# Middle pass: mask rows and third image turned by DMA in place of TensorE, the parts of the third image made before the turn

## The diff under test

TensorE no longer turns the thresholded mask and the normalised third image. The mask goes to rows by two DMA transposes per tile, issued first in SyncE's slot. The third image is normalised into a block order with a strided read, split into float16 high (ScalarE) and low parts (VectorE) while still in rows, and both parts are turned by a DMA transpose each, once the preceding convolution is through. High and low parts move forward in the slots of ScalarE and VectorE, and some of ScalarE's work changes its place around them. The weights are written over the variances, and the PSUM banks that the turns used are left to convolution and mask turn.

```diff
-        x3hat = sb("p2_x3hat", [P, FEAT])
+        x3hat = sb("p2_x3hat", [P, W, CH])
...
-        weight = sb("p2_weight", [P, 4, UNIT])
...
+        over_rows = sb("p2_over_rows", [P, C, 2, P], F16)
+        x3_hi, x3_lo = sb("p2_x3_hi", [P, W, CH], F16), sb("p2_x3_lo", [P, W, CH], F16)
...
+        def part_of(rows, g):
+
+            return rows[:, :, CH // GROUPS * g:CH // GROUPS * g + CH // GROUPS]
...
             def slot(t):
                 f = t + 3
                 g = t + 4
+                if exists(t - 1, tiles):
+                    sp.wait_ge(over_done, t.times(2))
+                    sp.sem_inc(turn_clear, 1)
+                    need(sp, x3_done, t.times(2, -2))
+                    sp.sem_inc(turn_clear, 1)
+                    for o in range(2):
+                        sp.dma_start_transpose(out=over_rows[:, :, o, :], in_=flat(over[:, o])).then_inc(over_in, 16)
...
                     sp.dma_start(x3_d[t.times(1, -1)], x3[:]).then_inc(x3_stored, 16)
+                    sp.wait_ge(x3_lo_done, t.times(4))
+                    sp.sem_inc(turn_clear, 1)
+                    need(sp, conv_done, t.times(4, -4))
+                    sp.sem_inc(turn_clear, 1)
+                    for out, rows in ((x3T_hi, x3_hi), (x3T_lo, x3_lo)):
+                        sp.dma_start_transpose(out=out[:], in_=rows[:].rearrange("p w k -> p (w k)")).then_inc(x3T_in, 16)
...
-                if n >= 2 and exists(t + 1, tiles):
-                    pe.wait_ge(mask_in, t.times(4, n + 5))
-                elif n >= 2 and exists(t - 1, tiles):
-                    pe.wait_ge(x3_done, t.times(2, n - 3))
-
+                if n >= 2 and exists(t + 3, tiles):
+                    pe.wait_ge(mask_in, t.times(4, n + 13))
+                elif n < 2 and exists(t + 2, tiles):
+                    pe.wait_ge(mask_in, t.times(4, n + 9))
+                elif exists(t - 1, tiles):
+                    pe.wait_ge(y3_done, t.times(4, n - 3))
+                if n == 0:
+                    pe.wait_ge(x3T_in, t.times(32, 32))
                 steps = list(conv_steps(n))
                 for i, (w_in, j0, j1) in enumerate(steps):
-                    if w_in % 4 == 0 or i == 0:
-                        pe.wait_ge(x3_lo_done, t.times(4, max(n, w_in // 4) - 7))
...
             def slot(t):
-                cur, nxt, prv, old = (exists(t + k, tiles) for k in (0, 1, -1, -2))
+                cur, nxt, old = (exists(t + k, tiles) for k in (0, 1, -2))
                 if cur:
                     unit(t, 0, 0, 0)
                     unit(t, 0, 0, 1)
                 if old:
-                    conv(t, 0)
-                    conv(t, 1)
-                if prv:
-
-                    for j in range(2):
-                        if old:
-                            pe.wait_ge(x3_lo_done, t.times(4, j - 5))
-
-                        pe.wait_ge(over_done, t.times(2, j - 1))
-                        for k in range(8):
-                            last = nc.tensor.transpose(rows_ps[j][:, P * k:P * k + P], over[:, k % 2, CG * j + k // 2, :], ident16)
-                        last.then_inc(tr_over, 1)
+                    conv(t - 2, 0)
+                    conv(t - 2, 1)
                 if cur:
                     unit(t, 0, 1, 0)
                     unit(t, 0, 1, 1)
@@ -940,10 +948,10 @@
 
                     pe.wait_ge(xhat_done, t.times(1, 2))
                     for j in range(4):
-                        if j >= 2 and prv:
-                            pe.wait_ge(x3_done, t.times(2, j - 3))
-                        elif old:
+                        if old and j < 2:
                             pe.wait_ge(y3_done, t.times(4, j - 7))
+                        elif exists(t - 3, tiles):
+                            pe.wait_ge(y3_done, t.times(4, j - 11))
                         else:
                             need(pe, mask_in, t.times(4, j + 1))
                         cg, half = j // 2, j % 2
@@ -955,20 +963,8 @@
                     unit(t, 1, 0, 0)
                     unit(t, 1, 0, 1)
                 if old:
-                    conv(t, 2)
-                    conv(t, 3)
-                if prv:
-
-                    pe.wait_ge(x3hat_done, t.times(1))
-                    for j in range(4):
-                        if old and (j >= 2 or not nxt):
-                            pe.wait_ge(y3_done, t.times(4, j - 7))
-                        elif nxt:
-                            pe.wait_ge(mask_in, t.times(4, j + 5))
-
-                        for k in range(4):
-                            last = nc.tensor.transpose(ps[j][:, P * k:P * k + P], blocks_of(x3hat[:])[:, :, 4 * j + k], ident)
-                        last.then_inc(tr_x3, 1)
+                    conv(t - 2, 2)
+                    conv(t - 2, 3)
...
-                act.activation(weight[:, u % 4, :], var[:, u % 4, :], ACT.Exp, scale=-10.0).then_inc(weight_done, 1)
+                act.activation(var[:, u % 4, :], var[:, u % 4, :], ACT.Exp, scale=-10.0).then_inc(weight_done, 1)
...
+            def normalise_x3(t, half):
+                need(act, x3_lo_done, t.times(4))
+                act.wait_ge(rooted[1], t.times(1, 1))
+                for g in (2 * half, 2 * half + 1):
+                    act.activation(part_of(x3hat, g), group(x3[:], g).rearrange("p (k w) -> p w k", w=W), ACT.Identity,
+                                   bias=shift[1][:, g:g + 1], scale=rstd[1][:, g:g + 1]).then_inc(x3hat_done, 1)
+
+            def high_x3(t):
+                need(act, x3T_in, t.times(32))
+                need(act, x3_lo_done, t.times(4))
+                for g in range(GROUPS):
+                    act.wait_ge(x3hat_done, t.times(4, g + 1))
+                    act.activation(part_of(x3_hi, g), part_of(x3hat, g), ACT.Copy).then_inc(x3_hi_done, 1)
...
                 if prv:
-                    need(act, tr_x3, t.times(4, -4))
-                    normalise(t - 1, 1, x3hat[:], x3[:], x3hat_done)
+                    normalise_x3(t - 1, 0)
                 if cur:
                     fsquare(t, 1, 0, 0)
+                if prv:
+                    normalise_x3(t - 1, 1)
+                if cur:
+                    square(t, 1, 1)
+                    fsquare(t, 1, 0, 1)
+                if prv:
+                    high_x3(t - 1)
                 if old:
                     copy_y3(t - 2, 2)
                     copy_y3(t - 2, 3)
                 if cur:
-                    square(t, 1, 1)
-                    fsquare(t, 1, 0, 1)
+                    weigh(t, 1, 0, 0)
+                    fsquare(t, 1, 1, 0)
+                    weigh(t, 1, 0, 1)
...
-                if prv:
-                    for j in range(4):
-                        act.wait_ge(tr_x3, t.times(4, j - 3))
-                        act.activation(x3T_hi[:, 4 * j:4 * j + 4, :], ps[j][:].rearrange("p (k b) -> p k b", k=4),
-                                       ACT.Copy).then_inc(x3_hi_done, 1)
...
+            def x3_low(t, g):
+                dve.wait_ge(x3_hi_done, t.times(4, g + 1))
+                need(dve, x3T_in, t.times(32))
+                dve.tensor_tensor(part_of(x3_lo, g), part_of(x3hat, g), part_of(x3_hi, g), ALU.subtract).then_inc(x3_lo_done, 1)
...
+                    dve.wait_ge(over_in, t.times(32))
                     for j in range(2):
-                        dve.wait_ge(tr_over, t.times(2, j - 1))
-                        dve.tensor_tensor(x3[:, 1024 * j:1024 * j + 1024], rows_ps[j],
-                                          xs[:, (t - 1).place(4), 1024 * j:1024 * j + 1024], ALU.add).then_inc(x3_done, 1)
+                        at = slice(FEAT // 2 * j, FEAT // 2 * j + FEAT // 2)
+                        dve.tensor_tensor(x3[:, at], over_rows[:].rearrange("p c o b -> p (c o b)")[:, at],
+                                          xs[:, (t - 1).place(4), at], ALU.add).then_inc(x3_done, 1)
...
                 if cur:
                     differences(t, 1, 0, 1)
+                if prv:
+                    for j in range(4):
+                        x3_low(t - 1, j)
                 if cur:
                     differences(t, 1, 1, 0)
                     weighted(t, 1, 0, 0)
                     weighted(t, 1, 0, 1)
                     threshold(t, 0)
                     differences(t, 1, 1, 1)
-                if prv:
-                    for j in range(4):
-                        x3_low(t - 1, j)
```

More of the change, by code:

```diff
@@ L757, in pass_2 @@
         ps = banks("a") + banks("b")
-        ps = ps[2:] + ps[:2]
-        rows_ps = [bank[:].bitcast(F16) for bank in ps[2:]]
         x_in = [sem(f"p2_x_in{i}") for i in range(4)]
@@ L777, in pass_2 @@
         over_done = sem("p2_over")
-        tr_over = sem("p2_tr_over")
+        over_in, turn_clear = sem("p2_over_in"), sem("p2_turn_clear")
         x3_done = sem("p2_x3_done")
         x3hat_done = sem("p2_x3hat_done")
-        tr_x3, x3_hi_done, x3_lo_done = sem("p2_tr_x3"), sem("p2_x3_hi"), sem("p2_x3_lo")
```

(48 more changed lines are left out.)

## The program it belongs to

```python
x = x + tt_matvec([core0, core1, core2], _gn(x)) + bias     # layer 0
x = x + relu(batch_norm(conv3x3(_gn(x)) + b))               # layer 1
x = x + edge_mask(_gn(x))                                   # layer 2
x = x + relu(batch_norm(conv3x3(_gn(x)) + b))               # layer 3

def edge_mask(x):                                           # layer 2
    mask = clip(x, 0, 1)
    for _ in range(2):
        filtered = blur7x7(mask)
        var = max(blur7x7(mask * mask) - filtered ** 2, 0)
        w = exp(-10 * var)
        mask = w * filtered + (1 - w) * mask
    return mask > 0.5
```

## Baseline

| what | value |
|---|---|
| profiled execution, its own time | 6383.04 us |
| its span in the profile | 6381.2 us |
| PE busy | 5740.4 us (90%) |
| DVE busy | 3528.0 us (55%) |
| ACT busy | 2658.0 us (42%) |
| POOL busy | 2030.0 us (32%) |
| DMA queue q1, packets' time as share of 16 engines' span | 40.7% |
| one tile of the middle pass, 4505.80 to 4545.20: PE / DVE / ACT / POOL busy | 39.40 / 32.72 / 28.10 / 12.80 us of 39.40 |
| TensorE clock granted in that tile | 1.00 |

### One profiled run, no edit

How to read it: one execution, slowest core, us unless ns; L and a number is a source line. 1 busy time by engine, 2 the same in 40 slices (tenths; PEclk the granted TensorE clock), 3 DMA queues, 4 the chain that set the end, 5 groups by cost and what they waited for, 6 DMA issues and landing times. The chain is left out here.

```text
span 6381.2 us, 86337 instructions
## 1 busy us (share of the span) xinstructions
PE 5740.4 (90%) x28328; PEld 3036.1 (48%) x28328; DVE 3528.0 (55%) x7485; ACT 2658.0 (42%) x4163; POOL 2030.0 (32%) x2127
## 2 busy tenths in 40 slices
PE   7999999999999999999959999999999999997000
PEld 4454444544454444544435555555555555554000
DVE  5333333333333333333338888888888888886333
ACT  3111111111111111111127777777777777774777
POOL 2343333333333333333323333333333333331000
PEclk9999999999999999999979999999999999998555
DMA  2444444443444434443432333333333333321999
GB/s 55 100 106 119 107 99 103 115 114 100 99 107 119 106 100 103 116 113 100 100 117 96 109 106 108 110 106 106 106 106 106 106 106 106 106 94 78 419 425 404
DMA packets 658451, 813.03 MB, mean 127 GB/s; under 512 B 575480, under 2 KB 575736, under 8 KB 576120
## 3 DMA queue, kind: packets, MB, share of 16 engines
q1 hardware_dynamic: 658176, 809.32, 40.7%
HBM read 338.38 MB, written 336.59 MB: 106 GB/s over the span
## 5 line engine op out<-in xcount | busy, mean ns | idle before, releaser
L557 PE MATMUL p_tt<-tt_hi,p_xT_hi 128*128 128x512 f16 x4096 | 1553.5, 379 | 25.6 <-DMA p_xT_lo<-p_x_lo 19.7
L557 PE MATMUL p_tt<-tt_lo,p_xT_hi 128*128 128x512 f16 x4096 | 1553.4, 379 | 0.0
L557 PE MATMUL p_tt<-tt_hi,p_xT_lo 128*128 128x512 f16 x4096 | 1553.3, 379 | 0.0
L646 DVE SCALAR_TENSOR_TENSOR p_x<-p_tt,p_x 128x512 f32<-128x512 f32 x256 | 177.1, 692 | 1477.5 <-PE p_tt L557 1477.5
L590 ACT ACTIVATE p_x_hi<-p_hat 128x512 f16<-128x512 f32 x256 | 161.6, 631 | 1939.3 <-DVE p_hat L664 1928.1
L890 PE MATMUL p_f<-p_mask,p_blur 128*128 128x512 f32 x2048 | 966.6, 594 | 1.0 <-ACT p_fsq L984 1.0
L896 PE MATMUL p_q<-p_sq,p_blur 128*128 128x512 f32 x2048 | 962.4, 592 | 1.1 <-ACT p_sq L1000 1.1
L852 POOL TENSOR_TENSOR p_mask<-p_mask,p_step 128x512 f32<-128x512 f32 x256 | 327.0, 1278 | 1351.3 <-DVE p_step L1116 1349.5
L557 PEld LDWEIGHTS p_tt<-tt_hi,p_xT_hi 128*128 128x128 f16 x4096 | 401.0, 98 | 508.4 <-DMA p_xT_lo<-p_x_lo 20.0
L557 PEld LDWEIGHTS p_tt<-tt_hi,p_xT_lo 128*128 128x128 f16 x4096 | 401.0, 98 | 483.6 <-issue 1.1
L557 PEld LDWEIGHTS p_tt<-tt_lo,p_xT_hi 128*128 128x128 f16 x4096 | 401.0, 98 | 475.5 <-issue 1.1
(11 more groups left out here) (119 smaller groups left out, 9019.8 us busy)
## 6 DMA issues: line engine op xcount, KB each, us to landing
x_rows<-p_x SPq DMA_DIRECT2D x128, 1024.0 KB, 6.3
y_rows<-p_y SPq DMA_DIRECT2D x128, 1024.0 KB, 4.0
p_y<-y_rows SPq DMA_DIRECT2D x128, 1024.0 KB, 7.2
p_x<-x_rows SPq DMA_DIRECT2D x128, 1024.0 KB, 7.5
p_x<-in_x_dram SPq DMA_DIRECT2D x64, 1024.0 KB, 8.5
out_dram<-p_relu SPq DMA_DIRECT2D x64, 1024.0 KB, 9.1
p_xT_hi<-p_x_hi SPq DMA_TRANSPOSE x256, 2.4
p_xT_lo<-p_x_lo SPq DMA_TRANSPOSE x256, 2.5
```

The costliest lines, as they stand in the source:

```text
L557: last = nc.tensor.matmul(tt_ps[n % 2][:], a[:, k, :], group(b[:, k, :], n), start=(k == 0 and i == 0), stop=(k == BLOCKS - 1 and i == 2))
L646: dve.scalar_tensor_tensor(group(x1[:], g).rearrange("p (n k) -> p n k", k=W), tt_ps[g % 2][:].rearrange("p (k n) -> p n k", k=W), 1.0 / T ...
```

## Expected

TensorE, busy for all 39.40 us of a middle-pass tile, was taken as the bound; 36.7 + 1.5 + 0.8 + 0.9 + 0.6 = 40.5 us, 1.1 more for each of 64 tiles, gave 6450 us, range 6330 to 6540.

## Timing with the edit

Run time went up by 2.8%.

The changed kernel takes 6558.25 us (median of 4 runs, 6555.29 to 6560.7); the kernel before, run beside it, 6382.22 us. The ratio is 1.0277 (95% interval 1.0261 to 1.0292): 176 us slower, 2.75 us for each of the 64 tiles.

A forecast was written before the change was run, and what follows sets the result against it.

The forecast's parts named there:

- What the change saves: TensorE, middle pass: mask turns (about 0.9 us) and third-image turns (about 1.8 us) go, so a tile falls from 39.40 to 36.7 us.
- The uncovered chain: Before blur unit 1,1,1: copy of y3, statistics, difference take at least 4.9 us, TensorE has about 3.4 to fill: 1.5 us.
- ScalarE's delay of the copy: On ScalarE the copy of y3 now stands behind the high parts, whose normalisation reads with a stride: about 0.8 us more.
- The low parts ahead of a difference: On VectorE four low parts run before the difference of unit 1,1,0: about 0.9 us lost at the next two units.
- The DMA turns landing late: The third image's two full-size transposes land near the convolution's start, 11.1 us into unit 1,1,1: about 0.6 us lost.

## Review

### Why the prediction was wrong

The direction was right, slower, but the size was not: 68 us slower was forecast, with a range up to 6540 us, and 176 us were measured.

The main cause of the outcome: taking the turns from TensorE uncovers a chain on the other engines, from the last convolution over the copy of y3 (ScalarE) and its statistics (VectorE) to the difference that frees the PSUM bank of the tile's last blur unit (1,1,1); and the change makes that chain longer, since ScalarE now comes late to the copy. TensorE idles 3.14 us a tile there and then runs the unit 2.14 us too slowly. With the two copies put ahead of the high parts, and nothing else altered, the kernel took 6382.31 us, the time of the kernel before, in place of 6558.25 us.

- **What the change saves** was forecast as 2.7 us of TensorE a tile, down to 36.7 us. This held: a tile of 41.73 us after the change (4523.51 to 4565.24) has a gap of 3.15 us and 1.78 us of slow clock, which leaves 36.8.
- **The uncovered chain** was forecast at 1.5 us. This held: with the copies first the gap is 1.49 us in three tiles of four. (The forecast took the chain as at least 4.9 us; its rows give 4.83 to the end of the difference, and with the copies first TensorE started 4.93 us behind the convolution.)
- **ScalarE's delay of the copy** was forecast at 0.8 us and was mis-sized. The copies end 2.47 us behind the convolution where they ended 0.80 us behind it before: 1.67 us. The forecast gave 0.8 to the high parts and the strided normalisation together, without working it out. The stride alone is 4 times 0.46 us (1263 ns against 802 in order), the high parts are 2.2 us; with the normalisation read in order the kernel took 6390.59 us.
- **The clock** was no term of the sum, and it is the step that failed: the forecast took idle time of TensorE to cost only itself. After the gap the granted clock of the 5.2 us window is 0.67, between the full 2.4 GHz and the lower level, 1.2 GHz, and the unit takes 5.0 to 6.5 us in place of 3.43, 2.14 us more in the mean. Filling the gap with eighteen useless matmuls brought 69 us of the 176 back. The Trainium skill, "TensorE: Matmul & The Clock Gate", section on the HAM clock gate, says of it that "the default state is throttled, and activity releases the throttle"; by that rule a gap can be paid for again behind its end, and the trace agrees: 0.67 in the window behind the gap, 1.00 in the next one.
- **The low parts ahead of a difference** (0.9 us) cost nothing that shows after the change, since the slow unit gives VectorE the time: the unit after it follows without a wait. With the copies first, where the clock mostly stays, the next unit starts 3.74 us after unit 1,1,1 in place of 3.43, so 0.31 us of it appears, and 0.1 at the unit after that.
- **The DMA turns landing late** (0.6 us) did not happen. The transposes of the third image were issued at 4533.18 and 4534.95 and land a median 4.4 and 4.9 us after issue, so by about 4540; the convolution began at 4542.18, right behind the unit before it. That is 12.1 us after unit 1,1,1 started (4530.10), where the forecast put it at 11.1 and three units at full clock give 10.3. The turns themselves are no net burden: with them in place, and only the statistics of y3 moved back on VectorE, the kernel took 6302.96 us, 1.2% less than before the change.

In sum, 36.7 + 1.5 + 0.8 + 0.9 + 0.6 = 40.5 us was forecast for a tile; 36.7 + 3.14 + 2.14 = 42.0 was found. The clock added 2.14 us and ScalarE's delay 0.87 that were not in the sum; two terms of 1.5 us together did not come. That the forecast still pointed the right way is in part luck: the saving, the chain and the delay as forecast give 39.0 us, less than the 39.4 before.

One tile in four takes 0.9 to 2.5 us more than its neighbours with the copies first, with the ordered read and with the filler. It is the tile behind the turn of the four-tile loop, where VectorE's next instruction came 3.6 us after the branch. This is read from the traces alone: no run takes the loop away.

### What to carry to other kernels

Work that is taken from the busiest engine may have been covering a chain on the others: follow what its next instruction waits for, and count from the last operation that starts that chain. Look then at what stands ahead of the chain on each in-order engine; here the order of two groups on ScalarE was worth 176 us, and the place of one group of statistics on VectorE 255 us (6558.25 to 6302.96). A gap on TensorE is to be priced with the slow matmuls that can follow it (2.14 us behind a gap of 3.14 here).

### What was not expected of the hardware

A gap's length alone did not tell whether the clock fell: with the copies of y3 put first a wait of 2.27 us was followed by a slow blur (3.58 us), with the third image read in order a wait of 2.78 us by a full-speed one (1.95 us). What decides between the two stays open.

VectorE and GpSimd slowed each other here once VectorE had both inputs in SBUF. Before, VectorE added mask rows from PSUM to the image in 2.35 us for the two halves, beside a GpSimd mask update of 1.27 us. After, with the rows in SBUF, both got longer. Two rows of the kernel before, then two after:

```profile
4515.37 2.35 DVE L1144 TENSOR_TENSOR p_x<-p_a,p_x 128x1024 f32<-128x1024 f16 x2
4515.54 1.27 POOL L852 TENSOR_TENSOR p_mask<-p_mask,p_step 128x512 f32<-128x512 f32 x1 [1.39 <-DVE p_step L1116]
...
4547.90 3.43 DVE L1151 TENSOR_TENSOR p_x<-p_over_rows,p_x 128x1024 f32<-128x1024 f16 x2
4548.06 2.18 POOL L869 TENSOR_TENSOR p_mask<-p_mask,p_step 128x512 f32<-128x512 f32 x1 [1.40 <-DVE p_step L1121]
```

The Trainium skill, "SBUF — State Buffer", section "SBUF: two separate sides", says that a VectorE operation with two SBUF inputs and a GpSimd one that reads SBUF lock a shared pair of ports against each other. The trace agrees: 1.1 us more on VectorE and 0.9 on GpSimd for the same pair of operations, and 4.24 in place of 2.49 us for the low parts where the later statistics of y3 set them beside a GpSimd addition. The SBUF source itself costs nothing: the shortest single addition took 1.21 us after the change as before it. The 1.1 us lie on the path to TensorE's gap: ScalarE waits 0.31 us for that mask update and 0.61 us for the variance that VectorE makes behind the additions (until 4552.56), and from there it works without a break up to the copies of y3. So up to 0.9 us of the copies' lateness, as an estimate from these two waits, may come from here; no run takes it away.
